# Projection halves as four 32-column matmuls side by side, with a new order inside the slots that carry recurrence steps

**Profile.** How to read it: one execution, slowest core, us unless ns; L and a number is a source line. 1 busy time by engine, 2 the same in 40 slices (tenths; PEclk the granted TensorE clock), 3 DMA queues, 4 the chain that set the end, 5 groups by cost and what they waited for, 6 DMA issues and landing times.

```text
span 4234.0 us, 142362 instructions
## 1 busy us (share of the span) xinstructions
PE 4096.5 (97%) x55996; PEld 2911.8 (69%) x55996; DVE 3219.5 (76%) x11427; ACT 2790.9 (66%) x8600; POOL 1776.4 (42%) x2639
## 2 busy tenths in 40 slices
PE   8996999999999999999999999999999999999998
PEld 6775767767667666676676767767667666676666
DVE  4445888888887888878888788888888888876554
ACT  3333677676676776767667677676676766767775
POOL 0002444444444444444444444444444444445553
PEclk6556999999999999999999999999999999999998
DMA  5001334333333433433433343343343343334341
GB/s 187 32 23 51 102 96 133 104 100 121 119 101 107 132 107 97 137 106 92 129 120 94 117 123 101 97 142 106 97 132 102 100 125 121 94 112 138 120 132 53
DMA packets 313610, 455.37 MB, mean 108 GB/s; under 512 B 213488, under 2 KB 241392, under 8 KB 299632
## 3 DMA queue, kind: packets, MB, share of 16 engines
q1 hardware_dynamic: 312944, 446.26, 34.6%
HBM read 380.01 MB, written 66.19 MB: 105 GB/s over the span
## 4 chain that ended last, share of the span: by engine, by line
PE 65%; DVE 13%; ACT 7%; issue 4%; POOL 3%; DVEq 0%; POOLq 0%; ACTq 0%
PE mm L924 15%; PE gates L177 14%; PE st L1026 7%; PE st L1003 4%; PE st L995 4%; PE pt L967 4%; PE st L953 4%; PE tt L936 3%; PE dd L983 3%; PE pt L1053 3%; PE dd L1026 3%; ACT pr L1237 2%; PE pt L1061 2%; POOL rsd L850 1%; DVE u L1538 1%
## 5 line engine op out<-in xcount | busy, mean ns | idle before, releaser
L791 POOL TENSOR_TENSOR turned<-raw,rotl 128x256 f32<-128x256 f32 x768 | 672.6, 888 | 1118.4 <-issue 572.3
L924 PE MATMUL mm<-wqkv,xa 128*128 128x512 f32 x2304 | 1103.2, 602 | 0.6 <-DVE xa L1417 0.6
L177 PE MATMUL gates<-whp,hist 128*6 128x256 bf16 x21504 | 742.5, 273 | 20.9 <-DVE hist L219 0.6
L1237 ACT ACTIVATE pr<-st,nb,qn 128x128 f32<-128x128 f32 x1536 | 687.4, 467 | 35.1 <-DVE nb L1492 32.4
L924 PEld LDWEIGHTS mm<-wqkv,xa 128*128 128x128 f32 x2304 | 394.4, 191 | 324.7 <-issue 311.4
L177 PEld LDWEIGHTS gates<-whp,hist 128*6 128x6 bf16 x21504 | 438.7, 85 | 255.1 <-DVE hist L219 165.8
L184 ACT ACTIVATE state<-gsum 128x16 f32<-128x16 f32 x896 | 191.6, 214 | 460.0 <-DVE gsum L196 453.8
L192 DVE STREAM_TRANSPOSE turns<-gates 128x256 f32<-128x256 f32 x896 | 400.6, 447 | 76.7 <-PE gates L177 49.7
L188 ACT ACTIVATE gates<-state 128x4 f32<-128x4 f32 x1032 | 181.3, 176 | 302.3 <-DVE state L206 302.3
L1026 PE MATMUL st<-xnT,w 128*128 128x128 f32 x2688 | 347.2, 282 | 1.9 <-ACT xnT L1186 0.9
L1026 PEld LDWEIGHTS st<-xnT,w 128*128 128x128 f32 x2688 | 314.4, 192 | 46.8 <-issue 41.4
(11 more groups left out here) (107 smaller groups left out, 8282.3 us busy)
## 6 DMA issues: line engine op xcount, KB each, us to landing
wqkv<-in_Wqkv SPq DMA_DIRECT2D x288, 512.0 KB, 4.6
w<-in_W SPq DMA_DIRECT2D x48, 1408.0 KB, 6.3
wo<-in_Wo SPq DMA_DIRECT2D x48, 1024.0 KB, 4.9
w<-in_W SPq DMA_DIRECT2D x48, 768.0 KB, 4.6
kT<-k_windows SPq DMA_DIRECT2D x96, 256.0 KB, 5.6
va<-v_windows SPq DMA_DIRECT2D x96, 256.0 KB, 5.7
k_windows<-kT SPq DMA_DIRECT2D x96, 256.0 KB, 4.1
v_windows<-vb SPq DMA_DIRECT2D x96, 256.0 KB, 4.6
```

Source lines behind the costliest of these rows:

```text
L177: last = nc.tensor.matmul(g[j * QUAD:j * QUAD + PARTS * BATCH, 0:GM * QUAD].rearrange("p (m c) -> p m c", c=QUAD), self.parts(t - 1, k), w ...
L791: ins = nc.gpsimd.tensor_tensor(dst[:, :, a, :], src[:, :, 1 - a, :], tab[:, :, a, :].broadcast_to([P, 8, HALF]), ALU.mult)
L924: ins = nc.tensor.matmul(mm[c % 2][:, :], shifted(xa, y.b, k), wqkv[:, c, k, :], start=(k == 1), stop=(k == 0))
L1237: ins = nc.scalar.activation(pr[:, q, n * TILE:(n + 1) * TILE], columns(st[q % 2], n), ACT.Exp, bias=nb[:, at:at + 1], scale=qn[:, x.b, he ...
```

**Old kernel.**

- time, median of 3: 4236.12 us (4235.53 to 4237.19)
- the profiled execution's own time: 4235.78 us, its span 4234.0 us
- TensorE (PE) busy: 97% of the span
- VectorE (DVE) / ScalarE (ACT) / GpSimd (POOL) busy: 76% / 66% / 42%
- chain that ended last: PE 65%, DVE 13%, ACT 7%
- granted TensorE clock, mean: 0.954 of full speed

**Task.**

```python
for t in range(1024):                         # LSTM, the recurrence
    a = x[:, t] @ Wx + b + h @ Wh             # [2, 1024]: i, f, o, g
    c = sigmoid(f) * c + sigmoid(i) * tanh(g)
    h = sigmoid(o) * tanh(c)
for i in range(6):                            # layers on hs, [2, 1024, 256]
    qkv = shift_tokens(x) @ Wqkv[i]           # 256 -> 3072: THE PROJECTION
    q, k = rotary(l2norm(q) * qs), rotary(l2norm(k) * ks)   # 16 heads of 64
    x = windowed_softmax_attention(q, k, v) @ Wo[i] + x     # windows of 64, own and previous
    xn = layernorm(shift_tokens(x)) * g + b
    a, gate = split(xn @ W1[i] + b1)
    x = (a * gelu(gate)) @ W2[i] + b2 + x
out = x_in + x
```

**Patch.** Each half is written as four matmuls, each with 32 of the 128 tokens as stationary columns, writing its own 32 partitions of the PSUM bank; the same 512 weight columns move through each. `QUAD` is 32 and `QUADS` is 4. The lists of all four engines for slots with steps are also put in another order. TensorE's part of the diff, whole:

```diff
@@ -921,7 +921,10 @@
                             act_mm.wait(pe, y, c - 1)
                         else:
                             act_mm.wait(pe, y, c + 5, back=1)
-                    ins = nc.tensor.matmul(mm[c % 2][:, :], shifted(xa, y.b, k), wqkv[:, c, k, :], start=(k == 1), stop=(k == 0))
+                    for j in range(QUADS):
+                        rows = slice(j * QUAD, (j + 1) * QUAD)
+                        ins = nc.tensor.matmul(mm[c % 2][rows, :], shifted(xa, y.b, k)[:, rows], wqkv[:, c, k, :], start=(k == 1), stop=(k == 0),
+                                               skip_group_check=True)
                     if k == 0:
                         pe_mm.inc(ins)
 
@@ -1064,32 +1067,32 @@
 
                 if steps.n:
                     scores(x, 0)
+                    qkv(y, 0, 1)
                     recur()
-                    qkv(y, 0, 1)
                     qkv(y, 0, 0)
                     qkv(y, 1, 1)
                     qkv(y, 1, 0)
                     recur()
-                    turn_p(x, 0)
                     qkv(y, 2, 1)
                     qkv(y, 2, 0)
+                    turn_p(x, 0)
                     scores(x, 1)
                     recur()
-                    turn_p(x, 1)
                     qkv(y, 3, 1)
                     qkv(y, 3, 0)
+                    turn_p(x, 1)
+                    qkv(y, 4, 1)
+                    recur()
                     values(x, 0)
-                    recur()
                     turn_qk(y, 0)
                     turn_p(x, 2)
                     wo_first(x, 0)
+                    turn_p(x, 3)
+                    recur()
+                    values(x, 1)
                     wo_first(x, 1)
+                    wo_last(x, 0)
                     recur()
-                    turn_p(x, 3)
-                    qkv(y, 4, 1)
-                    values(x, 1)
-                    recur()
-                    wo_last(x, 0)
                     wo_last(x, 1)
                     qkv(y, 4, 0)
                     turn_stream(x)
@@ -1115,10 +1118,10 @@
                     turn_qk(y, 2)
                     w2_first(x, 0)
                     w2_first(x, 1)
+                    w2_last(x, 0)
                     recur()
+                    w2_last(x, 1)
                     turn_qk(y, 3)
-                    w2_last(x, 0)
-                    w2_last(x, 1)
                 else:
                     scores(x, 0)
                     qkv(y, 0, 1)
```

More of the change, by code:

```diff
@@ L852, in slot @@
                 if steps.n:
+                    edge_a(x)
                     rot_table(x)
@@ L856, in slot @@
                     turn(y, 1, 0)
-                    seeds(0, 4)
-                    edge_a(x)
-                    norm(y, 0)
                     turn(y, 1, 1)
                     turn(y, 2, 0)
+                    turn(y, 2, 1)
+                    norm(y, 0)
+                    edge_b(x)
                     norm(y, 1)
-                    turn(y, 2, 1)
-                    edge_b(x)
                     rstd(x)
-                    edge_b_keep(x)
                     norm(y, 2)
@@ L869, in slot @@
                     turn(y, 3, 1)
+                    edge_b_keep(x)
+                    v_copy(y, 4)
                     norm(y, 3)
-                    v_copy(y, 4)
+                    seeds(0, 4)
                     seeds(4, SLOTS)
@@ L1285, in slot @@
                     exp(x, 0, 1)
+                    exp(x, 0, 2)
                     gate_tanh()
-                    exp(x, 0, 2)
+                    exp(x, 0, 3)
                     cell_tanh()
-                    exp(x, 0, 3)
+                    exp(x, 1, 0)
                     square(y, 0)
                     raw_copy(y, 0)
-                    exp(x, 1, 0)
                     exp(x, 1, 1)
@@ L1301, in slot @@
                     raw_copy(y, 1)
+                    square(y, 2)
+                    raw_copy(y, 2)
                     take_p(x, 0)
-                    take_p(x, 1)
[L1304 to L1309, removed]
+                    exp(x, 2, 0)
+                    gate_tanh()
+                    exp(x, 2, 1)
+                    exp(x, 2, 2)
+                    cell_tanh()
+                    exp(x, 2, 3)
+                    take_p(x, 1)
                     exp(x, 3, 0)
-                    take_o(x, 0)
                     exp(x, 3, 1)
                     exp(x, 3, 2)
+                    exp(x, 3, 3)
                     gate_tanh()
-                    exp(x, 3, 3)
+                    take_o(x, 0)
                     cell_tanh()
                     take_p(x, 2)
-                    square(y, 2)
-                    raw_copy(y, 2)
                     take_p(x, 3)
+                    square(y, 3)
+                    gate_tanh()
+                    take_o(x, 1)
+                    cell_tanh()
                     gate_tanh()
                     cell_tanh()
[L1323 to L1326, removed]
                     raw_copy(y, 3)
-                    take_v(y, 4)
                     take_turned(y, 0)
@@ L1335, in slot @@
                     cell_tanh()
-                    take_turned(y, 1)
+                    take_v(y, 4)
                     gelu(x, 0)
-                    gate_tanh()
                     gelu(x, 1)
                     gelu(x, 2)
-                    cell_tanh()
+                    gate_tanh()
                     gelu(x, 3)
                     gelu(x, 4)
+                    cell_tanh()
+                    take_turned(y, 1)
                     gelu(x, 5)
                     gate_tanh()
-                    take_turned(y, 2)
                     cell_tanh()
                     mask_seed(y, 0)
+                    mask_seed(y, 1)
+                    take_turned(y, 2)
                     take_v(y, 5)
-                    mask_seed(y, 1)
                     gate_tanh()
+                    take_turned(y, 3)
                     cell_tanh()
-                    take_turned(y, 3)
                 else:
@@ L1561, in slot @@
                     row_bias(x, 0)
+                    row_max(x, 1)
                     gate_turn()
                     gate_sum()
+                    row_bias(x, 1)
                     uv()
                     cell()
-                    row_max(x, 1)
                     h_full()
                     h_rest()
+                    h_third()
                     row_inv(x, 0)
-                    h_third()
-                    row_bias(x, 1)
                     row_scale(x, 0)
-                    rot_mul(y, 0)
                     gate_turn()
                     gate_sum()
+                    rot_mul(y, 0)
                     rot_sum(y, 0)
                     uv()
+                    row_inv(x, 1)
                     cell()
-                    row_inv(x, 1)
                     row_scale(x, 1)
@@ L1583, in slot @@
                     h_third()
-                    fin_add(y, 0)
                     row_max(x, 2)
+                    row_bias(x, 2)
                     gate_turn()
                     gate_sum()
-                    row_bias(x, 2)
-                    row_max(x, 3)
+                    rot_mul(y, 1)
                     uv()
                     cell()
-                    rot_mul(y, 1)
+                    row_max(x, 3)
                     h_full()
@@ L1595, in slot @@
                     h_rest()
+                    row_inv(x, 2)
                     h_third()
-                    row_inv(x, 2)
+                    fin_add(y, 0)
                     row_scale(x, 2)
@@ L1600, in slot @@
                     gate_sum()
-                    fin_add(y, 1)
+                    rot_sum(y, 1)
+                    row_inv(x, 3)
                     uv()
                     cell()
[L1604 to L1607, removed]
                     row_scale(x, 3)
[L1609 to L1613, removed]
                     h_full()
@@ L1620, in slot @@
                     gate_sum()
+                    fin_add(y, 1)
+                    uv()
+                    cell()
+                    h_full()
+                    h_rest()
+                    h_third()
                     fin_scale(y, 1)
+                    gate_turn()
+                    gate_sum()
                     uv()
@@ L1641, in slot @@
                     gate_sum()
-                    rot_sum(y, 3)
                     uv()
@@ L1648, in slot @@
                     fin_add(y, 2)
-                    fin_add(y, 3)
                     gate_turn()
                     gate_sum()
+                    rot_sum(y, 3)
                     uv()
                     cell()
+                    fin_add(y, 3)
                     h_full()
@@ L1665, in slot @@
                     cell()
+                    mult(x, 5)
                     h_full()
@@ L1669, in slot @@
                     fin_scale(y, 3)
-                    mult(x, 5)
                     gate_turn()
                     gate_sum()
```

(4 more changed lines are left out.)

**Estimate beforehand.** The prediction took TensorE, busy for 97% of the span, to bound the kernel. Halves stay near 0.9 us and borders gain 0.4 us a slot over 96 slots, so 4236 - 40 = 4196 us, range 4125 to 4420.

**Effect.** Slower: a run takes 1.7% more time than it did.

The changed kernel takes 4309.04 us (4307.76 to 4309.96) against 4236.26 us in the same comparison; the ratio is 1.0171, interval 1.0159 to 1.0183. It is 73 us slower.

A forecast was written before the change was run, and what follows sets the result against it.

The forecast's parts named there:

- TensorE bounds the kernel, so only its own list can move the end much: Whole kernel: TensorE is busy for 97% of the span, the projection's matmuls wait at most 0.6 us in total.
- Four float32 matmuls of 32 columns overlap fully, a half stays near 0.9 us: Projection halves: four narrow matmuls per 512 columns run side by side nearly fully, so a half keeps about 0.91 us.
- The rival: Projection halves: float32 streams overlap incompletely, halves 20% longer add 196 us, so 4430 us; slower was given 0.40.
- The new common form of projection and step gains 0.4 us a slot, 40 us: Projection-step borders: form changes of about 0.1 us each saved, about seven meetings a slot, 40 us over 96 slots.
- The new order may give a little back: Between steps: three halves, 2.7 us, cover the recurrence less than 3.63 us did; a little loss, no size given.

**Why the prediction was wrong.**

The forecast was 4196 us, faster; the kernel took 4309 us.

The main cause is the new order of the lists, which costs 100.6 us by itself; the narrow matmuls give 27 us of that back.

1. **TensorE bounds the kernel, so only its own list can move the end much.** Right for the kernel before, wrong for the changed one. TensorE is still busy for 96% of the span, but it now waits for VectorE where it did not: 40.6 us before the projection's matmuls instead of 0.6. With the new order and whole halves a slot with 11 steps has 0.81 us of idle time on TensorE instead of 0.30. Over the 84 slots with steps that is about 43 of the order's 100.6 us.

2. **Four float32 matmuls of 32 columns overlap fully, a half stays near 0.9 us.** Right. Three halves between two steps took 2.58 us, 0.86 each. From the last step to the end, nearly all slots without steps, it took 434.3 us after and 434.8 before. The rival, 20% more on each half and 4430 us, did not come.

3. **The new common form of projection and step gains 0.4 us a slot, 40 us.** Right in the mechanism, too large as a sum. The gain was taken over all 96 slots, but only 84 carry steps, which makes 34 us. Where four halves stand between two steps the gain is 0.30 us: with only those written narrow, the kernel took 4216.0 us against 4235.2. But I counted only the sides that touch a step. The sides that touch 128-column blocks became dearer, 0.58 for 0.50 us from transposes to halves, for one. With all halves narrow and the old order the balance is a loss, 4256.8 us against 4235.2; within the new order it is a gain of about 27 us (4335.8 against 4309.0), part of which is less waiting (0.68 us of idle time a slot for 0.81).

4. **The new order may give a little back.** This is the step that failed, and it holds the main cause. I read the order as the means to put like forms together and gave it no term in the sum. With the new order alone and whole halves the kernel took 4335.8 us against 4235.2: the order costs 100.6 us, more than the whole change lost. The place was wrong too. I named the stretch of three halves between two steps, and in the changed kernel the step behind it never waits long enough to be seen; the waits stand at the seam between two slots and at the third step.

5. **What the order costs.** With whole halves, TensorE's blocks in a slot with 11 steps come to 41.09 us instead of 40.40, about 58 us over 84 slots, and the waits make the other 43. This split is read from the traces, not shown by a run of its own. Why the blocks are longer is open: the halves stand in seven blocks instead of six and sum to 11.27 us for 10.89, but the changes of the array's form rose only from 26 to 27 a slot. The wait at the seam is shown to its root. VectorE's product of 8 columns in the slot's last step (`uv`) ran into GpSimd's rotary table and took 0.99 us instead of 0.16, so the addition that TensorE needs came late. With the table alone moved behind GpSimd's next two products the kernel took 4285.8 us, 23 less. Part of the wait came back at the third step (33.0 us for 4.7), where VectorE's new list has a rotary product of 512 columns inside the recurrence step. That second root is read from the trace only. Putting back pieces made it worse: with the seam as before on TensorE and VectorE the kernel took 4348.1 us, with the long product still in place and now 1.37 us, and with TensorE's list and whole halves as before beside the three new lists 4583.8 us.

**What to carry to other kernels.**

Sum the borders on both sides of every block: here a narrow block gained 0.10 us on the way in and 0.20 on the way out between two steps, and cost about 0.04 to 0.14 us a side more than a whole one beside other forms. So write a block narrow only where both neighbours are. When a change comes with a new order, price the order by itself, as a term with both signs: read which work covers each step of a recurrence, which long instructions the new list puts inside the step, and where short instructions of VectorE will meet long ones of GpSimd. Do not judge an order by one list of it, since the three new lists beside TensorE's old one cost 348 us here; a single instruction moved with its reason in the trace gained 23 us.

**What the runs showed that I had not expected.**

- Four float32 streams of 128 x 512 with 32 stationary columns each run exactly as fast as one with 128, where I had expected nearly: 0.86 us a half, against 2009.66 - 2008.80 = 0.86 us for a whole half ahead of a block of its own form, in TensorE's timeline of the kernel before:

```profile
2008.80 1.02 PE L924 MATMUL mm<-wqkv,xa 128*128 128x512 f32 x2
2009.66 0.39 PE L1013 MATMUL st<-ident,xb 128*128 128x128 f32 x2
```

- A VectorE product of 8 columns took 0.99 us beside a GpSimd product of 0.72 us, six times its own 0.16.
- Three engines' lists in another order than TensorE's cost 348 us, 8%, though each of them was idle for about a quarter of the span or more (VectorE is busy for 76%, ScalarE 66%, GpSimd 42% in the kernel before).
